# The order of TensorE's work in a slot, and a LayerNorm cut into single pieces, in a four-stage attention kernel

## The diff under test

PE's order in a slot was: scores_t of the first head, score tiles 0 and 1, first turn, scores_t of the second head, score tile 2, (extra tile), output sums, score tile 3, second turn. It becomes: both scores_t, score tiles 0 and 1, first turn, output sums, score tile 2, (extra tile), score tile 3, second turn. On DVE the four bn_stats, the four aggregations and the four normalising operations no longer stand in blocks at one place. Each bn_stats and each normalising operation stands alone behind one maximum; the four aggregations stay together. The places in the slots shift with that.

```diff
--- before.py
+++ after.py
@@ -100,10 +100,12 @@
 }
 
 
-NXT_STATS_AT = (6, 1)
-NXT_NORMALISE_AT = (8, 0)
-X_STATS_AT = (8, 1)
-X_NORMALISE_AT = (10, 1)
+
+
+NXT_STATS_AT = {(6, 0): 0, (6, 2): 1, (6, 3): 2, (7, 0): 3, (7, 1): T}
+NXT_NORMALISE_AT = {(8, t): t for t in range(T)}
+X_STATS_AT = {(9, 0): 0, (9, 1): 1, (9, 2): 2, (9, 3): 3, (10, 0): T}
+X_NORMALISE_AT = {(11, t): t for t in range(T)}
 EXTRA_AT = 1
 STORE_AT = 7
 
@@ -812,33 +814,41 @@
                 nc.vector.tensor_tensor(guide_sel[:, :, 0:H], guide_sel[:, :, 0:H],
                                         guide_norms[:, 0, :].unsqueeze(1).broadcast_to([P, KT, H]), ALU.mult).then_inc(g_step, 1)
 
-            def statistics(B, f):
-                if f == OWN:
-                    dve.wait_ge(x_loaded.sem, x_loaded.after(B, f))
+            def statistics(B, f, piece):
+                x = x_new if f == OWN else x_res
+                if piece < T:
+                    if f == NXT:
+                        dve.wait_ge(turn_free.sem, turn_free.after(B, "out", piece // 2))
+                    elif piece == 0:
+                        dve.wait_ge(x_loaded.sem, x_loaded.after(B, f))
+                    last = nc.vector.bn_stats(bn[:, piece, :], x[:, piece, :])
+                    if piece == T - 1:
+                        last.then_inc(bn_done.sem, 1)
                 else:
-                    dve.wait_ge(turn_free.sem, turn_free.after(B, "out", 1))
+                    xn_done.wait_earlier(dve, B, 1, f)
+                    dve.wait_ge(bn_done.sem, bn_done.after(B, f))
+                    for t in range(T):
+                        last = nc.vector.bn_aggr(mean_var[:, t, :], bn[:, t, :])
+                    last.then_inc(stats_done.sem, 1)
+
+            def normalise(B, f, t):
+                if t == 0:
+                    dve.wait_ge(rstd_done.sem, rstd_done.after(B, f))
+
+                    before, key = front_before(B, f)
+                    if before is not None:
+                        turn_full.wait(dve, before, key, 1)
                 x = x_new if f == OWN else x_res
+                last = nc.vector.tensor_scalar(xn[:, t, :], x[:, t, :], mean_var[:, t, 0:1],
+                                               rstd[:, t:t + 1], ALU.subtract, ALU.mult)
+                if t == T - 1:
+                    last.then_inc(xn_done.sem, 1)
+
+            def layer_norm(B, f):
+                for piece in range(T + 1):
+                    statistics(B, f, piece)
                 for t in range(T):
-                    last = nc.vector.bn_stats(bn[:, t, :], x[:, t, :])
-                last.then_inc(bn_done.sem, 1)
-
-                xn_done.wait_earlier(dve, B, 1, f)
-                dve.wait_ge(bn_done.sem, bn_done.after(B, f))
-                for t in range(T):
-                    last = nc.vector.bn_aggr(mean_var[:, t, :], bn[:, t, :])
-                last.then_inc(stats_done.sem, 1)
-
-            def normalise(B, f):
-                dve.wait_ge(rstd_done.sem, rstd_done.after(B, f))
-
-                before, key = front_before(B, f)
-                if before is not None:
-                    turn_full.wait(dve, before, key, 1)
-                x = x_new if f == OWN else x_res
-                for t in range(T):
-                    last = nc.vector.tensor_scalar(xn[:, t, :], x[:, t, :], mean_var[:, t, 0:1],
-                                                   rstd[:, t:t + 1], ALU.subtract, ALU.mult)
-                last.then_inc(xn_done.sem, 1)
+                    normalise(B, f, t)
 
             def register_queries(B):
 
@@ -990,8 +1000,7 @@
                 if B.s == 0:
                     guide_products()
                     for b in range(X_AHEAD):
-                        statistics(B + b, OWN)
-                        normalise(B + b, OWN)
+                        layer_norm(B + b, OWN)
                         if b < OWN_AHEAD:
                             take_turn(B + b, "v", 0)
                             take_turn(B + b, "v", 1)
@@ -1009,34 +1018,33 @@
             def body(B):
                 kind = STAGES[B.s]
 
-                def normal(slot, place):
-                    here = (slot, place)
+                def normal(slot, t):
+                    here = (slot, t)
                     if there(B.s, B.n - 1) and has_next((B + (-1)).s):
-                        if here == NXT_STATS_AT:
-                            statistics(B + (-1), NXT)
-                        if here == NXT_NORMALISE_AT:
-                            normalise(B + (-1), NXT)
+                        if here in NXT_STATS_AT:
+                            statistics(B + (-1), NXT, NXT_STATS_AT[here])
+                        if here in NXT_NORMALISE_AT:
+                            normalise(B + (-1), NXT, NXT_NORMALISE_AT[here])
                     if B.s == 0 and B.n + X_AHEAD < NB:
-                        if here == X_STATS_AT:
-                            statistics(B + X_AHEAD, OWN)
-                        if here == X_NORMALISE_AT:
-                            normalise(B + X_AHEAD, OWN)
+                        if here in X_STATS_AT:
+                            statistics(B + X_AHEAD, OWN, X_STATS_AT[here])
+                        if here in X_NORMALISE_AT:
+                            normalise(B + X_AHEAD, OWN, X_NORMALISE_AT[here])
 
                 for slot in range(H):
                     m = max_head(B.s, B.n, slot)
-                    for place in range(2):
-                        if m:
-                            maximum(B + m[0], m[1], 2 * place)
-                        if place and kind == SPLIT and slot == EXTRA_AT:
+                    for t in range(T):
+                        if t == T - 1 and kind == SPLIT and slot == EXTRA_AT:
                             extra_max(B)
                         if m:
-                            maximum(B + m[0], m[1], 2 * place + 1)
-                        if place and m and m[1] % G == G - 1:
+                            maximum(B + m[0], m[1], t)
+                        if t == T - 1 and m and m[1] % G == G - 1:
                             shift(B + m[0], m[1] // G)
-                        for k, off, i in turns_of(B.s, B.n, slot, place):
-                            if k in DVE_TURNS:
-                                take_turn(B + off, k, i)
-                        normal(slot, place)
+                        if t % 2:
+                            for k, off, i in turns_of(B.s, B.n, slot, t // 2):
+                                if k in DVE_TURNS:
+                                    take_turn(B + off, k, i)
+                        normal(slot, t)
                 if there(B.s, B.n + 1):
                     register_queries(B + 1)
 
@@ -1045,8 +1053,7 @@
                     if k in DVE_TURNS:
                         take_turn(B, k, i)
                     if (k, i) == ("out", 1) and has_next(B.s):
-                        statistics(B, NXT)
-                        normalise(B, NXT)
+                        layer_norm(B, NXT)
 
             run(dve, first, body, finish)
 
@@ -1355,15 +1362,15 @@
                     (h0, c), (h1, _) = chunks_of(slot)
                     off, g, kt = values_of(slot)
                     scores_t(B, h0, c, 0)
+                    scores_t(B, h1, c, 1)
                     max_tile(0)
                     max_tile(1)
                     turns(0)
-                    scores_t(B, h1, c, 1)
+                    if there(B.s, B.n + off):
+                        output_sums(B + off, g, kt)
                     max_tile(2)
                     if kind == SPLIT and slot == EXTRA_AT:
                         extra_tile(B)
-                    if there(B.s, B.n + off):
-                        output_sums(B + off, g, kt)
                     max_tile(3)
                     turns(1)
```

## The computation

```python
x = x + attn_a(layernorm(x), Wq, bq, Wk, bk, Wv, bv, Wo, bo)        # causal mask
x = x + ffn(layernorm(x), g_info, W_qkv, W_proj, b_proj)            # keys of the token's own class
x = x + attn_b(layernorm(x), Wqkv, Wo)                              # rotary embedding
x = x + ffn(layernorm(x), g_info, W_qkv, W_proj, b_proj)

# each of them
scores = einsum('bhqd,bhkd->bhqk', q, k) / sqrt(16)   # masked by stage
out = einsum('bhqk,bhkd->bhqd', softmax(scores), v) @ Wo
```

## Baseline

| | us |
|---|---|
| time before, median of 3 | 4944.91 |
| lowest to highest | 4940.63 to 4948.76 |
| the profiled execution, its own time | 4945.49 |
| its span in the trace | 4943.7 |
| PE busy | 4445.3 (90%) |
| DVE busy | 3209.4 (65%) |
| ACT busy | 2548.2 (52%) |
| POOL busy | 1656.7 (34%) |

### One profiled run, no edit

One profiled execution on the slowest core, in us unless ns is written; L12 is line 12 of the kernel. 1 busy time (PEld: TensorE's weight loads), 2 busy tenths in 40 slices (PEclk: granted clock), 3 DMA queues, 4 the chain that ended last, 5 costly groups with the idle time before them and its releaser, 6 DMA issues.

```text
span 4943.7 us, 70632 instructions
## 1 busy us (share of the span) xinstructions
PE 4445.3 (90%) x26116; PEld 1877.8 (38%) x26116; DVE 3209.4 (65%) x6576; ACT 2548.2 (52%) x3362; POOL 1656.7 (34%) x922
## 2 busy tenths in 40 slices
PE   4899999999969999899898999999999699999998
PEld 2454545454423333333333333333333233333333
DVE  4555555555447776767676676676676277777776
ACT  1444444444425555555455555555555255666565
POOL 2354545454432344352534334334324400000000
PEclk8999999999979999999999999999999799999999
DMA  4453535344322333423333334334333133333331
GB/s 131 122 155 118 156 114 156 124 150 127 107 89 82 92 114 96 114 83 113 99 96 112 98 113 120 96 106 120 98 104 120 54 86 90 89 89 90 91 89 44
DMA packets 302406, 525.36 MB, mean 106 GB/s; under 512 B 58348, under 2 KB 236272, under 8 KB 285680
## 3 DMA queue, kind: packets, MB, share of 16 engines
q1 hardware_dynamic: 259568, 485.19, 33.7%
q10 hardware_dynamic: 42496, 35.66, 2.2%
HBM read 317.10 MB, written 201.46 MB: 105 GB/s over the span
## 4 chain that ended last, share of the span: by engine, by line
PE 71%; DVE 17%; DMA 6%; issue 3%; ACT 3%; POOL 1%; DVEq 0%; ACTq 0%; SPq 0%; POOLq 0%
PE o_ps L1249 17%; PE scores L1197 16%; PE scores_t L1228 11%; DVE neg_max L864 10%; PE turn_ps L1277 10%; DMA q_stack<-shift_rows 5%; PE turn_ps L1324 5%; PE turn_ps L1284 4%; PE turn_ps L1255 4%; DVE bn L822 2%; DVE xn L839 2%; PE turn_ps L1289 1%; DVE shift_parts L874 1%; PE scores L1200 1%; PE scores L1212 1%
## 5 line engine op out<-in xcount | busy, mean ns | idle before, releaser
L864 DVE TENSOR_REDUCE neg_max<-scores 128x1 f32<-128x512 f32 (+3 forms) x4096 | 2489.2, 636 | 1285.9 <-PE scores L1197 760.0
L1065 ACT ACTIVATE probs<-scores_t 128x1024 f32<-128x1024 f32 (+2 forms) x2048 | 1926.3, 947 | 1484.8 <-PE scores_t L1228 1007.3
L1197 PE MATMUL scores<-k_stack,q_stack 98*128 98x512 bf16 (+4 forms) x4096 | 1428.3, 371 | 239.6 <-DVE neg_max L864 179.5
L1228 PE MATMUL scores_t<-q_stack,k_stack 100*128 100x512 bf16 (+3 forms) x4096 | 1187.5, 364 | 59.2 <-DMA q_stack<-shift_rows 58.3
L1249 PE MATMUL o_ps<-probs,values 128*32 128x512 f32 (+1 forms) x8192 | 1021.4, 571 | 0.2 <-ACT probs L1065 0.2
L1197 PEld LDWEIGHTS scores<-k_stack,q_stack 96*128 96x128 bf16 (+1 forms) x4096 | 396.7, 97 | 1635.8 <-DVE neg_max L864 1209.1
L1228 PEld LDWEIGHTS scores_t<-q_stack,k_stack 100*128 100x128 bf16 x4096 | 378.4, 99 | 380.5 <-issue 137.7
L725 POOL TENSOR_TENSOR parts<-qk_f,parts 128x1024 bf16<-128x1024 f32 x128 | 272.6, 2130 | 660.3 <-ACT parts L1105 491.1
L745 POOL TENSOR_TENSOR sim_inv<-sim_parts,minus_half 128x64 f32<-128x64 f32 x32 | 337.7, 10552 | 249.9 <-DVE sim_parts L946 249.9
L738 POOL TENSOR_TENSOR x_res<-x_res,o_bias_s 128x1024 f32<-128x1024 f32 x32 | 75.6, 2362 | 956.8 <-DMA x_res<-x_after 956.8
L696 POOL TENSOR_SCALAR var_eps<-mean_var 128x4 f32<-128x4 f32 x64 | 14.7, 230 | 978.6 <-DVE mean_var L828 978.6
(11 more groups left out here) (117 smaller groups left out, 4035.2 us busy)
## 6 DMA issues: line engine op xcount, KB each, us to landing
q_stack<-q_parts SPq DMA_DIRECT2D x1536, 64.0 KB, 2.6
values<-v_stage SPq DMA_DIRECT2D x64, 1024.0 KB, 4.2
values<-values SPq DMA_DIRECT2D x64, 1024.0 KB, 6.2
k_parts<-parts SPq DMA_DIRECT2D x192, 256.0 KB, 2.7
q_parts<-parts SPq DMA_DIRECT2D x192, 256.0 KB, 3.3
k_stack<-k_parts SPq DMA_DIRECT2D x256, 192.0 KB, 3.2
k_stack<-k_parts SPq DMA_DIRECT2D x256, 128.0 KB, 3.2
x_after<-x_res ACTq DMA_DIRECT2D x48, 512.0 KB, 2.9
```

What stands on the lines that cost most here:

```text
L864: nc.vector.tensor_reduce(neg_max[:, h % G, t:t + 1], bank[:, 0:n], AX.X, ALU.max, negate=True).then_inc(max_done.sem, 1)
L1065: nc.scalar.activation(probs[c][:, h % G, 0:n], st[i][:, 0:n], ACT.Exp).then_inc(exp_done.sem, 1)
L1197: last = nc.tensor.matmul(bank[:, 0:n], q[0:r, h, t * P:(t + 1) * P], k[0:r, h, 0:n], start=True, stop=kind != CAUSAL)
L1228: last = nc.tensor.matmul(st[i][:, off:off + L - q0], k[0:ROWS, h, kt * P:(kt + 1) * P], q[0:ROWS, h, q0:L], start=True, stop=kind != CAUSAL)
```

## A guess before measuring

TensorE was taken to set the pace, interrupted by VectorE. Blocks 80 us less, order at most 15 less, extra tile about as much back, row shift 10 back; stated sum about 80 less, 4865 us, range 4800 to 4930.

## On the chip

Change in run time: -3.2%.

| | us |
|---|---|
| time before, median of 4 | 4946.84 |
| time after, median of 4 | 4789.07 (4780.01 to 4797.6) |
| ratio after to before | 0.968, 95% interval 0.9656 to 0.9704 |
| span of the profiled execution, before and after | 4943.7 and 4778.2 |

What follows compares the result with a forecast made beforehand.

Steps and rivals of the forecast that it cites:

- The blocks of the LayerNorm: VectorE's statistics and normalisation blocks delay PE's score tiles; cutting them gains 1.3 us for each of 61 blocks, 80 us.
- The split between the two kinds of block: Of PE's losses, about 1.4 us behind statistics should nearly vanish; most of about 0.9 us behind normalisation stays.
- The new order of PE: Score tiles in pairs: 0.2 us less waiting in slots without turns, about nothing with turns, 15 us at most.
- the extra tile: In PE's new order, now next to its neighbours, it takes back about as much as the order's 15 us at most.
- The growth of the waits for the row shift: PE's waits for the row shift by DMA may grow where slots become shorter: 10 us back.

## Looking back

### Why the forecast of 80 us less came out at 158

**The blocks of the LayerNorm: right, in kind and in size.** The forecast was that the blocks of four bn_stats with four aggregations, and of four normalisations, cost PE 1.4 and 0.9 us a time, and that cutting them gives 80 us. With that part alone the kernel takes 4862.76 us, 85 us less than the kernel before beside it. In stages 2 to 4 the gaps of over 0.6 us ahead of a score tile fell from 57.2 to 17.4 us. The split between the two kinds of block was right as well: behind the statistics such gaps took 43 us before (31 of them, 1.4 us each) and none after, while around the normalisation, in slots 8 and 9, the smaller gaps only went from 47 to 43 us.

**The new order of PE: the step that failed.** It was put at 15 us at most, with nothing gained in slots that have turns, and the same amount lost again at the extra tile. With the order alone the kernel takes 4831.59 us, 116 us less. That is the main cause of the measured time: the order is the larger part of the 158 us, and it acts chiefly by PE's waits for VectorE ahead of score tiles. Two PSUM banks hold the score tiles, so each tile needs the maximum of the tile two places before it: a 0.69 us operation of VectorE that starts 0.4 us after the matmul, plus whatever else VectorE has to do first. The old order put tile 2 only one head's scores_t (0.43 us) behind tiles 0 and 1, and the 1 us of output sums behind tile 2. The new order puts about 1 us of other work ahead of each pair of tiles. Measured from one matmul's start to the next, the distances ahead of score tiles shrink by 101 us with the order alone, by 87 us with the pieces alone and by 154 us with both. Both halves of the order are needed: moving the second transposed scores alone made the kernel 123 us slower (PE's visible waits for maxima 320.2 us instead of 179.5), moving the output sums alone 49 us slower (695 such waits instead of 301).

**Why it was missed.** I worked out the waits in an ideal slot, in which VectorE does nothing but maxima, and there the gain is indeed small: slots 12 and 13 of the last stage, which are such slots, went from 3.07 and 3.09 to 3.02 and 3.04 us. By the trace of the order alone, 224 slots without turns got shorter by 26 us in sum, 0.12 us each where the forecast had 0.2, and 796 slots with turns by 74 us, where it had nothing. Most of the gain lies where VectorE or ScalarE has more to do than maxima and probs. A second part was overlooked altogether: the turns themselves. The first turn of a slot now stands behind both transposed scores and not behind one, so that ScalarE or VectorE has 0.43 us more to empty turn_ps. The distance ahead of turns falls by 33 us: by 49 us ahead of first turns, while second turns take 17 us more. The second scores_t alone moved up lowers it by 38 us, the output sums alone by 1 us.

**The sum itself.** The terms as they were stated, 80 and 15 us less and 15 and 10 us back, come to 70 us and not to 80, and by the program 59 of the blocks lie inside the bodies and not 61. Neither slip accounts for the miss.

**The stalls that pull the clock down: not seen.** The forecast had no term for two engines that hold each other up. In stage 2 before, slot 2 took 9.3 us in 6 of 16 bodies and 3.9 us in the quickest. The timeline of the kernel before in such a slot, and PE's clock around it (busy time of each engine, then the granted clock, DMA share and GB/s):

```profile
1589.94 2.12 POOL L729 TENSOR_TENSOR parts<-rest,parts 128x1024 bf16<-128x1024 f32 x1
1589.98 2.12 DVE L874 CAST shift_parts<-neg_max 128x16 bf16<-128x16 f32 x1
...
1592.03 2.33 POOL L738 TENSOR_TENSOR x_res<-x_res,o_bias_s 128x1024 f32<-128x1024 f32 x1
...
1592.13 2.26 DVE L876 TENSOR_TENSOR shift_parts<-neg_max,shift_parts 128x16 bf16<-128x16 f32 x1
...
1595.17 0.61 PE L1197 MATMUL scores<-k_stack,q_stack 98*128 98x512 bf16 x1 [4.35 <-DVE neg_max L864]
...
1595.71 1.94 PE L1249 MATMUL o_ps<-probs,values 128*32 128x512 f32 x8
```

```profile
1586.00:1592.00 6.00, 4.53 (x35) 1.27 (x32) 4.84 (x6) 4.46 (x6) 5.84 (x3) 1.00 0.00 0
1593.00:1599.00 6.00, 3.83 (x13) 0.79 (x14) 4.15 (x6) 0.00 (x0) 1.36 (x1) 0.50 1.02 260
```

Two operations of VectorE on 16 columns, 0.17 us each where nothing holds them up, end within 0.05 us of the end of GpSimd's tensor operations beside them, after 2.12 and 2.26 us. PE then stands idle for 4.35 us, its granted clock falls from 2.4 to 1.2 GHz, and the output sums take 1.94 us instead of 1.06. The Trainium skill, "SBUF — State Buffer", section "Who interferes with whom", says that a VectorE operation with two inputs in SBUF contends with a GpSimd operation that reads SBUF, and that a cast can, in a mode that uses both of VectorE's ports. By the same section of the Trainium skill, for the casts in such a mode, the one that issues first has the shared ports for its whole instruction and the other is blocked. The trace agrees, with ends 0.04 and 0.03 us apart. In slot 2 of stage 2 both operations of such a pair took over 1.2 us in 7 of 16 bodies before, in 8 with the pieces alone, but in 1 with the order alone and in 1 after the change; one of the two was still caught in 7 bodies after it. So slot 2 of stage 2 falls from 6.84 to 4.81 us in the mean (32 us over 16 bodies; 27 us with the order alone, nothing with the pieces alone), and in stage 2 the stretches at the lower clock that begin inside bodies come to 31 us instead of 75. Nothing in the change aims at where the two engines meet, so this part of the gain is luck. No run took the stalls away by themselves, so how much of the gain would stay without them is open.

**What was given back: named, but too small, and elsewhere.** The growth of the waits for the row shift, the rows of negated maxima that come by DMA, was put at 10 us; it is 47 us (58.3 to 105.6 us visible), all of it from the order, and the distances ahead of the first transposed scores of a slot grow by 49 us in sum. Slot 15 of the last stage, whose end waits for a shift, went from 3.34 to 4.45 us. With maxima over half a tile the order cost only 8.5 us there, so late maxima ahead of the shift are probably a cause of it. The extra tile was put at up to 15 us back and gave nothing back in sum: PE's waits for ScalarE ahead of the next tile went from 1.7 to 12.7 us, but the distance ahead of the extra tile itself fell by 10.7 us.

**The parts don't add.** 116 us for the order alone and 85 us for the pieces alone make 201, the whole 158: 43 us are waits that either part removes. The size is loose, as single medians differ by some microseconds; the spans of the traced executions give 22 us.

**What stays open.** With each row maximum taken over half of its tile (0.42 us instead of 0.69) the order still gave 114 us (4684.64 us in the old order, 4571.04 us in the new), where I had expected 40 at most. By the traces, large gaps behind other VectorE work, 45 us in stages 2 to 4, take the place of the small ones behind maxima, and the loss at the row shift is 8.5 us instead of 51. No run separates all of these terms; that the two totals are so nearly the same looks like a coincidence and is not shown to be one.

### What to carry to other kernels

Where an in-order PE feeds another engine through two banks, spread the other work so that every pair of tiles has about as much PE work ahead of it as the release of its banks takes (here 0.4 us to the result and 0.69 us for the maximum, against about 1 us of work); judge a move only together with the one that rebalances it, since either half alone may be slower. Don't size such a move in an ideal slot: the slack pays off where the other engine is late for reasons of its own, and that shows in the distances between starts, only in part in the waits that stand beside a modelled busy time. Count what comes next in line, here the row shift by DMA, whose waits took back 47 us of the gain.

### What the runs showed of the hardware that was not expected

Two tiny VectorE operations in a row can both be caught by GpSimd: in the stretch above 0.17 us of work became 2.12 us and, directly behind it, 2.26 us, because the next GpSimd operation had started in between. A PE wait of 4.35 us behind them was followed by a stretch at 1.2 GHz, in which the same eight matmuls took 1.94 instead of 1.06 us. With maxima over half a tile, which took 0.42 us instead of 0.69 us, the kernel in the old order spent 13.7 us instead of 88.7 us in stretches at the lower clock that begin inside its bodies, and it was 266 us faster in all.
